# The first pair of heads rotated by VectorE alone, one reciprocal per pair of heads, and another order of TensorE's work

### What is the reference?

```python
q = input_embeds @ Wq.T + bq
k = input_embeds @ Wk.T + bk
v = input_embeds @ Wv.T + bv
q, k, v = (split_heads(q), split_heads(k), split_heads(v))
q, k = _apply_rope(q, k)             # q * cos + _rotate_half(q) * sin
scores = jnp.einsum('bhqd,bhkd->bhqk', q, k) * scale
attn = jax.nn.softmax(scores, axis=-1)
out = jnp.einsum('bhqk,bhkd->bhqd', attn, v)
return out.transpose(0, 2, 1, 3).reshape(B, S, NUM_HEADS * HEAD_SIZE) @ Wo.T + bo
```

### Which lines change?

Three things are changed together.

First, the first pair: the host gives the weights of q and k of pair 0 twice (`w0T`), once with the two halves of their rows swapped, and TensorE projects both. ScalarE evacuates the swapped product, VectorE reads the other one from PSUM, and VectorE writes the rotated rows of head 0 straight into the operands; head 1 still gets them by `spread`. The order of the loads and of the first projections changes with it, the second pair's k comes before its q, and some setting up moves from VectorE to GpSimd.

```diff
@@ sync, the loads and the prologue
-            sp.dma_start(wq, a["wqT"]).then_inc(ld_q, 16)
             sp.dma_start(xT[:, 0:S], a["xT"][:, 0:S]).then_inc(ld_q, 16)
+            sp.dma_start(w0[:], a["w0T"]).then_inc(ld_q, 16)
+            sp.dma_start(cos[:], a["cos"]).then_inc(ld_cos, 16)
+            sp.dma_start(b0[:], a["b0T"]).then_inc(ld_b0, 16)
+            sp.dma_start(sin[:], a["sin"]).then_inc(ld_rope, 16)
...
-            for k in range(2):
-                sp.wait_ge(e_done, k + 1)
+            for k in (1, 0):
+                sp.wait_ge(rope0_whole, k + 1)
+                sp.wait_ge(aug0, 2 * k + 2)
+                sp.wait_ge(e_done, PRO_ENTRIES - 1 - k)
                 swap(k)
-            sp.wait_ge(aug_zero, 2)
-            sp.wait_ge(rope0, 6)
-            spread(0, 0, old=False)
+            sp.wait_ge(memz[0], 1)
             spread(0, 1, old=False)
@@ tensor
             pe.wait_ge(ld_q, 32)
-            qk_pro("q", 0, ring[:, 0, :])
-            pe.wait_ge(ld_qk, 48)
-            qk_pro("k", 0, ring[:, 1, :])
+            qk_pro(w0[:, 0, :], in_ring(0)).then_inc(e_full, 1)
+            qk_pro(w0[:, 1, :], in_ring(1)).then_inc(qk0_full, 1)
+            qk_pro(w0[:, 2, :], (pE[:, 0, :], pE[:, 1, :])).then_inc(e_full, 1)
+            pe.wait_ge(e_done, 1)
+            qk_pro(w0[:, 3, :], in_ring(0)).then_inc(qk0_full, 1)
@@ vector
             for k in range(2):
+                dve.wait_ge(qk0_full, k + 1)
+                dve.scalar_tensor_tensor(qk_cos[:, k, :], ring[:, 1 - k, :], b0_f[:, 2 * k + 1:2 * k + 2], cos[:],
+                                         ALU.add, ALU.mult).then_inc(rope0, 1)
+                dve.wait_ge(ld_rope, 16)
                 dve.wait_ge(e_done, k + 1)
-                dve.tensor_tensor(qk_cos[:, k, :], qk_raw[:, k, :], cos[:], ALU.mult).then_inc(rope0, 1)
-            aug_ones(1)
+                dve.tensor_tensor(qk_swap[:, k, :], qk_swap[:, k, :], sin[:], ALU.mult).then_inc(rope0, 1)
+                dve.wait_ge(rope0, 2 * k + 2)
+                for b in BLOCKS[0]:
+                    to = (q_aug, k_aug)[k]
+                    dve.tensor_tensor(to[b:b + 32, 0, 0, :], qk_cos[b:b + 32, k, :], qk_swap[b:b + 32, k, :],
+                                      ALU.add).then_inc(aug0, 1)
             for k in range(2):
-                dve.wait_ge(swap_in[k], 32)
-                dve.tensor_tensor(qk_swap[:, k, :], qk_swap[:, k, :], sin[:], ALU.mult).then_inc(rope0, 1)
-            for k in range(2):
-                dve.wait_ge(rope0, 3 + k)
-                dve.tensor_tensor(qk_rope[:, k, :], qk_cos[:, k, :], qk_swap[:, k, :], ALU.add).then_inc(rope0, 1)
+                dve.tensor_tensor(qk_rope[:, k, :], qk_cos[:, k, :], qk_swap[:, k, :], ALU.add).then_inc(rope0_whole, 1)
```

```diff
-RECIP_AT = (5, 7)
+RECIP_AT = 3
...
-            def reciprocals(g, hp):
-                dve.wait_ge(out_copied, g * 2 + 2)
-                dve.reciprocal(recip[:, hp, :], o_sum[:, hp, :, DH]).then_inc(rec_done, 1)
+            def reciprocals(n, first=0, end=2):
+                dve.wait_ge(out_copied, 4 * n + 2 * end)
+                dve.reciprocal(recip[:, n % 2, first:end, :], o_sum[:, n % 2, first:end, :, DH]).then_inc(rec_done, end - first)
...
-                if g > 1 and half == 0:
-                    act.wait_ge(scaled, g - 1)
+                if g > 3 and half == 0 and g % 2 == 0:
+                    act.wait_ge(scaled, g - 2)
```

```diff
@@ odd_products
         if n + 2 < NB * PAIRS:
-            found.update({6: [("k", 0, n + 2)], 7: [("k", 1, n + 2)]})
+            found[4] = [("k", 0, n + 2), ("k", 1, n + 2)]
         if n + 1 < NB * PAIRS:
-            found[7] = [("v", 0, n + 1)] + found.get(7, [])
+            found[12] = [("v", 0, n + 1)]
     else:
         if n + 3 < NB * PAIRS:
-            found.update({1: [("q", 0, n + 3)], 7: [("q", 1, n + 3)]})
+            found[2] = [("q", 0, n + 3), ("q", 1, n + 3)]
         if n + 1 < NB * PAIRS:
-            found[12] = [("v", 1, n + 1)]
+            found[14] = [("v", 1, n + 1)]
@@ even_head, its first third
                 score(g, 0)
...
+                score(g, 1)
                 product(g - 1, 1, 5)
-                score(g, 1)
                 next_scores(g, 0)
                 score(g, 2)
...
-                product(g - 1, 1, 6, 7)
+                product(g - 1, 1, 6)
                 score(g, 3)
                 next_scores(g, 1)
+                product(g - 1, 1, 7)
                 score(g, 4)
+                projections(g, 4, 0, 1)
+                next_scores(g, 2)
+                projections(g, 4, 1, 2)
+                product(g, 0, 0)
+                score(g, 5)
...
@@ gpsimd, even heads
                     rotate_sin(n, 0)
+                    rotate_add(n, 0)
                     if g > 1:
                         scale(g - 2, 0)
-                    rotate_add(n, 0)
@@ scalar
-                    if s == 2 and g and g % 2 == 0:
+                    if s == 3 and g and g % 2 == 0:
                         copy_half(g - 1, 1)
-                    if s == 10:
+                    if s == 9 + g % 2:
                         copy_half(g, 0)
```

More of the change, by code:

```diff
@@ L107, in odd_entry, with spread_in @@
                 return ENTRY[g][s] + 1 + found.index((kind, half, n))
+def spread_in(n, h):
+    return n * 48 + 32 * h
 def slot_free(i):
@@ L144, in build @@
         bqk = sb("bqk", [P, 2, PAIRS], F32)
+        w0 = sb("w0", [P, 4, P], BF16)
+        b0 = sb("b0", [P, 4], BF16)
+        b0_f = sb("b0_f", [P, 4], F32)
         bvT = sb("bvT", [P, PAIRS], BF16)
@@ L238, in build @@
         ld_qk = sem("ld_qk")
+        ld_bias = sem("ld_bias")
+        ld_x = sem("ld_x")
         ld_v = sem("ld_v")
+        ld_cos = sem("ld_cos")
+        ld_b0 = sem("ld_b0")
+        bqk_done = sem("bqk_done")
         ld_rope = sem("ld_rope")
@@ L265, in build @@
         rope_done = [sem("rope_q_done"), sem("rope_k_done")]
+        qk0_full = sem("qk0_full")
         rope0 = sem("rope0")
+        aug0 = sem("aug0")
+        rope0_whole = sem("rope0_whole")
         w_split = sem("w_split")
@@ L404, in _ @@
                     maxima((g + 1) // 2 % 2, (g + 1) % 2)
+                if g % 2 == 0 and n > 1:
+                    turn_over(n - 2)
                 if g % 2 and n + 2 < NB * PAIRS:
@@ L484, in pv_mm, with qk_pro, in_ring @@
                 mm.then_inc(pv_done, 1)
-            def qk_pro(kind, n_p, to):
-                w = wq if kind == "q" else wk
+            def qk_pro(w, to):
                 for half in range(2):
-                    mm = pe.matmul(to[:, half * 512:half * 512 + 512], w[:, n_p * P:n_p * P + P],
-                                   xT[:, half * 512:half * 512 + 512], start=True, stop=True)
-                mm.then_inc(e_full, 1)
+                    mm = pe.matmul(to[half], w, xT[:, half * 512:half * 512 + 512], start=True, stop=True)
+                return mm
+            def in_ring(r):
+                return ring[:, r, 0:512], ring[:, r, 512:1024]
             pe.wait_ge(ld_q, 32)
-            qk_pro("q", 0, ring[:, 0, :])
-            pe.wait_ge(ld_qk, 48)
-            qk_pro("k", 0, ring[:, 1, :])
+            qk_pro(w0[:, 0, :], in_ring(0)).then_inc(e_full, 1)
[3 more added lines that the diff above has]
+            qk_pro(w0[:, 3, :], in_ring(0)).then_inc(qk0_full, 1)
             pe.wait_ge(ld_v, 16)
+            pe.wait_ge(e_done, 2)
             for half in range(2):
@@ L501, in _ @@
             mm.then_inc(e_full, 1)
[L502 to L506, removed]
+            pe.wait_ge(ld_qk, 32)
+            pe.wait_ge(rope0, 1)
+            qk_pro(wk[:, P:2 * P], in_ring(1)).then_inc(e_full, 1)
+            pe.wait_ge(e_done, 3)
+            qk_pro(wq[:, P:2 * P], (pE[:, 0, :], pE[:, 1, :])).then_inc(e_full, 1)
             for m in range(LEAD):
@@ L510, in _ @@
                     pe.wait_ge(max_done, KT)
+                    pe.wait_ge(e_done, PRO_ENTRIES - 1)
                     max_tr((PRO_ENTRIES - 1) % SLOTS, 0)
-                if m >= 2:
-                    pe.wait_ge(max_done, m - 1)
-                if m % KT == 0:
-                    pe.wait_ge(aug_in[m // KT], 32)
+                if m == 1:
+                    pe.wait_ge(e_done, PRO_ENTRIES - 2)
+                elif m == 0:
+                    pe.wait_ge(rope0, 3)
+                else:
+                    pe.wait_ge(max_done, m - 1)
+                if m == 0:
+                    pe.wait_ge(aug_zero, 1)
+                    pe.wait_ge(aug0, 4)
+                if m == KT:
+                    pe.wait_ge(aug_zero, 2)
+                    pe.wait_ge(aug_in[1], 32)
                 for half in range(2):
                     score_mm(m % 2, 0, m // KT, m % KT, half)
-            pe.wait_ge(ld_qk, 64)
+            pe.wait_ge(ld_x, 16)
             def fixed_row():
@@ L616, in even_head @@
                     projections(g, 2)
-                product(g - 1, 1, 6, 7)
+                product(g - 1, 1, 6)
                 score(g, 3)
```

(139 more changed lines are left out.)

63 lines of the change are left out of this document (28 added, 35 removed).

### Where does the old version spend its time?

One profiled execution on the slowest core, in us unless ns is written; L12 is line 12 of the kernel. 1 busy time (PEld: TensorE's weight loads), 2 busy tenths in 40 slices (PEclk: granted clock), 3 DMA queues, 4 the chain that ended last, 5 costly groups with the idle time before them and its releaser, 6 DMA issues.

```text
span 876.6 us, 20803 instructions
## 1 busy us (share of the span) xinstructions
PE 841.5 (96%) x8058; PEld 527.4 (60%) x8058; DVE 786.0 (90%) x1129; ACT 695.0 (79%) x1429; POOL 628.2 (72%) x396
## 2 busy tenths in 40 slices
PE   3979999999999999999999999999998999999997
PEld 1245555555555555555555555555566798888886
DVE  5969999999999999999999999999987767777876
ACT  3469999999999999999999999999997333333230
POOL 2577888988888888888889898887751445343544
PEclk9989999999999999999999999999999999999999
DMA  5243323323333333323333243232312233322233
GB/s 166 54 144 94 77 65 72 71 65 71 78 82 72 71 66 76 66 66 77 76 78 78 65 77 67 65 77 64 77 28 63 98 97 111 110 88 77 69 108 122
DMA packets 80228, 70.72 MB, mean 81 GB/s; under 512 B 53506, under 2 KB 57858, under 8 KB 80002
## 3 DMA queue, kind: packets, MB, share of 16 engines
q1 hardware_dynamic: 80130, 69.39, 32.5%
HBM read 22.86 MB, written 2.23 MB: 29 GB/s over the span
## 4 chain that ended last, share of the span: by engine, by line
POOL 43%; PE 26%; issue 18%; DVE 5%; DMA 3%; ACT 2%; SPq 2%; POOLq 0%; DVEq 0%; ACTq 0%
POOL qk_rope L1190 13%; POOL qk_cos L1179 13%; POOL qk_swap L1183 7%; POOL qk_raw L1172 7%; PE ring L732 5%; PE pE L732 5%; PE pO L766 4%; PE pE L766 4%; POOL stage L1166 3%; PE pE L570 2%; PE ring L454 2%; DVE nmax L843 2%; PE ring L541 1%; DMA qk_aug<-qk_aug 1%; PE pO L482 1%
## 5 line engine op out<-in xcount | busy, mean ns | idle before, releaser
L843 DVE TENSOR_REDUCE nmax<-ring 128x1 bf16<-128x1024 f32 x512 | 600.7, 1219 | 25.6 <-PE ring L454 18.5
L1120 ACT ACTIVATE prob<-pE 128x512 bf16<-128x512 f32 x1024 | 558.1, 708 | 13.6 <-PE pE L570 12.5
L570 PE MATMUL pE<-qk_aug 128*128 128x512 bf16 x1024 | 354.8, 382 | 8.1 <-DMA qk_aug<-nmax_t 5.5
L454 PE MATMUL ring<-qk_aug 128*128 128x512 bf16 x1024 | 310.9, 386 | 11.4 <-DMA qk_aug<-qk_rope 6.8
L482 PEld LDWEIGHTS pO<-vt,prob 128*128 128x128 bf16 x4096 | 209.0, 98 | 122.1 <-ACT o_sum L1086 12.0
L482 PE MATMUL pO<-vt,prob 128*128 128x65 bf16 x4096 | 245.4, 194 | 0.4 <-ACT o_sum L1086 0.4
L1183 POOL TENSOR_TENSOR qk_swap<-qk_swap,sin 128x1024 bf16<-128x1024 bf16 x62 | 131.5, 2122 | 76.0 <-DMA qk_swap<-qk_raw 76.0
L570 PEld LDWEIGHTS pE<-qk_aug 128*128 128x128 bf16 x1024 | 99.0, 97 | 102.2 <-ACT prob L1120 44.7
L1179 POOL TENSOR_TENSOR qk_cos<-qk_raw,cos 128x1024 bf16<-128x1024 bf16 x62 | 131.6, 2123 | 21.1 <-DVE qk_rope L838 12.2
L1190 POOL TENSOR_TENSOR qk_rope<-qk_cos,qk_swap 128x1024 bf16<-128x1024 bf16 x62 | 131.6, 2123 | 9.4 <-POOL qk_swap L1183 5.6
L454 PEld LDWEIGHTS ring<-qk_aug 128*128 128x128 bf16 x1024 | 86.7, 98 | 60.7 <-DVE nmax L843 14.1
(11 more groups left out here) (159 smaller groups left out, 788.4 us busy)
## 6 DMA issues: line engine op xcount, KB each, us to landing
qk_swap<-qk_raw SPq DMA_DIRECT2D x128, 128.0 KB, 2.3
qk_aug<-qk_rope SPq DMA_DIRECT2D x128, 128.0 KB, 2.3
arena<-gates SPq DMA_DIRECT2D x64, 256.0 KB, 4.9
out_dram<-sum SPq DMA_DIRECT2D x7, 256.0 KB, 2.3
raw_w<-in_w_upT SPq DMA_DIRECT2D x4, 384.0 KB, 3.8
qk_aug<-nmax_t SPq DMA_DIRECT2D x64, 2.0 KB
xtok<-in_xtok SPq DMA_DIRECT2D x1, 1024.0 KB
nmax_t<-nmax SPq DMA_TRANSPOSE x63, 2.3
```

Source lines behind the costliest of these rows:

```text
L454: mm = pe.matmul(ring[:, r, half * 512:half * 512 + 512], q_aug[:, par, h, q * P:q * P + P], k_aug[:, par, h, half * 512:half * 512 + 512] ...
L570: pe.matmul(pE[:, at % SLOTS, :], k_aug[:, g // 2 % 2, g % 2, s % 8 * P:s % 8 * P + P], q_aug[:, g // 2 % 2, g % 2, s // 8 * HALF:s // 8 * ...
L843: dve.tensor_reduce(nmax[:, hp, q:q + 1], ring[:, r, :], AX.X, ALU.max, negate=True).then_inc(max_done, 1)
L1120: act.activation(prob[:, s % PBUF, :], pE[:, at % SLOTS, :], ACT.Exp, scale=SCALE).then_inc(e_done, 1)
```

### How fast was the old version?

| what | value |
|---|---|
| median of three runs | 876.23 us (876.0 to 877.44) |
| the profiled execution, its own time | 878.37 us |
| its span | 876.6 us |
| granted TensorE clock over the span | 0.995 |
| TensorE busy | 841.5 us (96%) |
| VectorE busy | 786.0 us (90%) |
| ScalarE busy | 695.0 us (79%) |
| GpSimd busy | 628.2 us (72%) |

### What was predicted before the run?

The prediction took the prologue as a serial chain and the loop as without slack on ScalarE, VectorE and TensorE. 876.2 less 4.0 (start) less 1.5 (loop) gave 870.7 us, between 866 and 876.5.

### Did it help?

About level: a run takes 0.46% more time than it did.

| what | before | after |
|---|---|---|
| median of six runs | 876.12 us (875.46 to 877.84) | 881.2 us (878.94 to 882.85) |
| the profiled execution, its own time | 878.37 us | 878.94 us |
| its span | 876.6 us | 877.2 us |
| granted TensorE clock over the span | 0.995 | 0.99 |

The changed kernel is slower: ratio 1.0046, 95% interval 1.0026 to 1.0067, or 5.1 us by the medians. The profiled execution of the changed kernel is the fastest of its six, and that of the kernel before (878.37 us) is slower than all of its six, so the two traces show far less of the loss than the medians.

A forecast was written before the change was run, and what follows sets the result against it.

The forecast's parts named there:

- The start: Prologue: both transfers leave the serial path, first maximum 4.7 us earlier, 0.7 given back for crowded transfers and loads: 4.0 us gained.
- The loop: Loop: half of 52 reciprocals per 500 us disappear, but ScalarE has no free time; with the new order 1.5 us gained.
- The way to the other side that was named, TensorE's new order: Loop: both projection halves behind one exponential hold one back 0.25 us in 32 pairs, 8 us, giving 880; slower 0.13.

### Why was the prediction wrong?

Forecast were 870.7 us and a gain; measured were 881.2 us and a loss of 5.1 us.

**The main cause: GpSimd adds q's rotation ahead of scaling the finished head.** On a kernel that has the new prologue, the new order and room for two pairs but one reciprocal per head, this one exchange of two instructions took the time from 873.35 to 880.36 us, 7.0 us, nearly all of the 7.9 us by which the whole change lies above that kernel. On the changed kernel itself, with its joined reciprocals, undoing the exchange (with the transpose in its old place, which costs nothing by itself) gave 4.8 us back. The prediction didn't price it: it called ScalarE, VectorE and TensorE full and never mentions the GpSimd line of the diff, though GpSimd is busy for 85.47 of 100 us in the loop. GpSimd has little to spare. In each pair of heads it forms one loop with the swapping and spreading transfers: product of q, addition, bias of k, transfer of k's halves, product of k, addition, transfer of the rotated rows, and behind it on the same queue the transfer of the next q's halves, which the next product waits for. Its order before and after, in the timeline of GpSimd (start us, us; first the kernel of 873.35 us, which has the old order, then the kernel after):

```profile
492.91 2.12 POOL L1226 TENSOR_TENSOR qk_swap<-qk_swap,sin 128x1024 bf16<-128x1024 bf16 x1 [2.36 <-DMA qk_swap<-qk_raw]
494.99 1.04 POOL L1208 TENSOR_TENSOR stage<-o_sum,recip 128x512 bf16<-128x512 f32 x1
496.00 2.13 POOL L1233 TENSOR_TENSOR qk_rope<-qk_cos,qk_swap 128x1024 bf16<-128x1024 bf16 x1
498.10 1.12 POOL L1215 TENSOR_SCALAR qk_raw<-qk_raw,bqk 128x1024 bf16<-128x1024 bf16 x1
...
511.87 2.13 POOL L1226 TENSOR_TENSOR qk_swap<-qk_swap,sin 128x1024 bf16<-128x1024 bf16 x1 [1.63 <-DMA qk_swap<-qk_raw]
```

```profile
81.83 2.12 POOL L1227 TENSOR_TENSOR qk_swap<-qk_swap,sin 128x1024 bf16<-128x1024 bf16 x1 [1.87 <-DMA qk_swap<-qk_raw]
86.40 2.12 POOL L1234 TENSOR_TENSOR qk_rope<-qk_cos,qk_swap 128x1024 bf16<-128x1024 bf16 x1 [2.45 <-DMA qk_aug<-qk_aug]
88.47 1.05 POOL L1209 TENSOR_TENSOR stage<-o_sum,recip 128x512 bf16<-128x512 f32 x1
...
479.60 2.12 POOL L1227 TENSOR_TENSOR qk_swap<-qk_swap,sin 128x1024 bf16<-128x1024 bf16 x1 [1.63 <-DMA qk_swap<-qk_raw]
481.89 2.12 POOL L1234 TENSOR_TENSOR qk_rope<-qk_cos,qk_swap 128x1024 bf16<-128x1024 bf16 x1 [0.17 <-POOL qk_swap L1227]
483.97 1.04 POOL L1209 TENSOR_TENSOR stage<-o_sum,recip 128x512 bf16<-128x512 f32 x1
484.99 1.12 POOL L1216 TENSOR_SCALAR qk_raw<-qk_raw,bqk 128x1024 bf16<-128x1024 bf16 x1
...
499.55 2.12 POOL L1227 TENSOR_TENSOR qk_swap<-qk_swap,sin 128x1024 bf16<-128x1024 bf16 x1 [2.42 <-DMA qk_swap<-qk_raw]
...
518.72 2.13 POOL L1227 TENSOR_TENSOR qk_swap<-qk_swap,sin 128x1024 bf16<-128x1024 bf16 x1 [1.64 <-DMA qk_swap<-qk_raw]
```

With the scaling in between, the product's result is ready when the addition comes, and the transfer of the other rows has mostly landed: from the product's start to the bias's start it takes 5.19 us (498.10 less 492.91). Without it the addition waits 0.17 us for the product in each pair, and the bias of k starts 0.2 us later (5.39 us, 484.99 less 479.60). That is small, but the whole loop has little room. At its shortest, with nothing late, it takes 18.96 us in the old order (492.91 to 511.87) and 19.17 in the new (499.55 to 518.72), and an undisturbed pair of heads takes 19.46 us on ScalarE, so the spare time falls from 0.5 to 0.3 us. Where the transfer is late the exchange costs more, since the scaling now comes behind the wait and no longer inside it: at the same place in the first pairs, behind the same load of weights, the addition waited 1.23 us with the scaling first (at 85.73 us) and 2.45 us in the kernel after (at 86.40), which is the 1.04 us of the scaling and the 0.17 us on top.

q's own rotation ends earlier in the new order of an undisturbed pair (4.41 us behind the product's start instead of 5.22). It is k's rotation, behind the scaling, that ends later, and the rotated rows are sent only when both are there. TensorE's wait for them rises from 1.7 us in 500 to 4.9 with this exchange alone and to 7.0 in the changed kernel. Not every pair is stopped: one that isn't takes 19.46 us from first maximum to first maximum in the kernel before the change (200.33 to 219.79) as in the kernel after (220.07 to 239.52). Of the 31 intervals between the first exponentials of successive pairs, 20 are under 19.5 us in the trace of the 873.35 us kernel and 11 with the exchange; the loss is made of such single stops. The exchange as the cause is shown by the run; this account of how it acts is read from the traces.

A transfer of these 128 KB took 2.3 us from issue to landing in both kernels. By the page "DMA: Bandwidth & Descriptors" of the Trainium skill (Anatomy of one DMA), one costs about 2.0 us and its bytes by 436 GB/s, an estimate of 2.3 us here; that is written of a transfer issued by GpSimd, and this trace agrees with it for one of SyncE. The page "Perfetto Trace Analysis" of the Trainium skill (Identifying the Most-Contended Engine) takes the engine with the highest occupancy as the one to optimize first. The occupancy pointed to ScalarE, at 99 of 100 us in the loop; the measured loss came from an engine at 85, through a chain of waits.

**The start: 4.0 us of gain expected; right.** The forecast counted VectorE's work ahead of the first maximum as 7.2 us and so put that maximum at 14.0 us, 4.7 us earlier; it came at 14.59 us, 4.1 us earlier. VectorE's work took 7.9 us: each addition on 32 partitions 0.7 us and not 0.6, and the other operations 0.05 to 0.1 us more than forecast. GpSimd's rotation of the second pair, expected to start about 1 us earlier, started 2.0 us later (16.66 instead of 14.68 us) and still ended 3.0 us earlier (29.15 instead of 32.13), as its wait of 4.92 us for the swapped halves was gone. With the prologue alone the kernel took 872.2 us, 5.1 us less than the kernel before timed beside it (2.8 to 6.7 us by the interval).

**The loop: 1.5 us of gain expected for reciprocals and order together; this step failed.** It is the term that was wrong in sign: the loop lost 7.8 us without the new prologue (885.08 against 877.28 us) and 9.0 us with it (881.2 against 872.2). The reciprocals did fall by 3.8 us in 500, and ScalarE had no use for it, as argued: an undisturbed pair takes the same 19.46 us with them and without, 41 instructions of ScalarE that mostly start 0.48 to 0.49 us apart (0.27 us behind a copy of 260 columns). But the prediction counted reciprocals as work only and not as something waited for: joined, with the scaling kept first, the reciprocal held GpSimd back for 9.2 us in 500, and the kernel took 876.4 instead of 873.35 us. That cost, 3.1 us, doesn't add to the 7.0 us of the addition first, since with the addition ahead the reciprocal is ready in time (the kernel after shows no wait for it); both together, with the late transpose, cost 7.9. Step by step, from the prologue alone: 872.2 us, with TensorE's order 873.35, with the joined reciprocals 876.4, with the addition first and the later transpose 881.2. The transpose's place alone cost nothing (872.89 against 873.35 us).

**The way to the other side that was named, TensorE's new order, at 880 us: nearly the right time for the wrong reason.** Its reason was an exponential held back by 0.25 us in each of 32 pairs, 8 us. With that order, the new prologue and everything else as it was but for the room, the kernel took 873.35 us against 872.2: 1.2 us, not clear of noise. Beside GpSimd's new order and the joined reciprocals it costs more: with TensorE's old order in the changed kernel the time was 878.3 us instead of 881.2, 2.9 us less, and those intervals do not overlap. That is still not 8 us, and no pair loses it regularly, as the undisturbed pair of 19.46 us shows. In a kernel with room for one pair only, the same order took 878.7 us, because ScalarE's earlier copies then wait for GpSimd's scaling (4.8 us in 500); the changed kernel doesn't have that wait. That the total came out near 880 us is luck for this rival.

**What stays open.** Stops were also seen with the old order of GpSimd, in the kernel before too. Those of the first pairs stand behind loads of expert weights on the same queue; why a single transfer lands late once these are done, the traces don't say. Why late rows cost more in TensorE's new order was read from one stop in the trace, where a k projection stands behind the score that waits and ScalarE waits 2.21 us for it; no run isolates that.

### What carries over to other kernels?

An engine at 85% can set the pace if its instructions and transfers form a loop about as long as the busiest engine's (here 19.0 to 19.2 us of 19.46); price every reordering on it. Independent work between a product and the sum that reads it is not in the way: here a scaling of 1.04 us hid 0.17 us of dependency and part of the landing of a transfer, and moving it away cost 7 us. Before joining small operations into a later one, ask who waits for the result; and test a part on a base that has the change's buffers, or a wait that the change never had will answer instead.

### What did the runs show of the hardware?

The clock column of the profile can mislead at a start. From 15 to 35 us it says 1.00 for the kernel before, 0.80 for the kernel after and 0.57 with the prologue alone (PEclk is the third number from the end; first the kernel before, then the prologue alone):

```profile
15.00:35.00 20.00, 14.84 (x36) 2.72 (x36) 16.34 (x15) 1.55 (x4) 12.20 (x6) 1.00 0.41 105
```

```profile
15.00:35.00 20.00, 17.41 (x45) 3.84 (x46) 18.63 (x16) 4.33 (x10) 15.33 (x9) 0.57 0.40 105
```

It looks as if the shorter start had cost the clock. The matmuls say otherwise. In the kernel before, four of 512 columns took 1.86 us at 17.61 us and a pair of them 1.03 us at 4.71 us; at 31.73 us a pair takes 0.61. With the prologue alone four take 1.02 us at 13.59 us already. First a row of the kernel before, then two with the prologue alone:

```profile
31.73 0.61 PE L454 MATMUL ring<-qk_aug 128*128 128x512 bf16 x2 [0.38 <-DVE nmax L843]
```

```profile
10.51 0.60 PE L507 MATMUL pE<-xT,wqkv 128*128 128x512 bf16 x2 [0.49 <-ACT vt L1133]
...
13.59 1.02 PE L472 MATMUL ring<-qk_aug 128*128 128x512 bf16 x4 [2.47 <-DVE qk_aug L868]
```

So the kernel before ran at the lower level, 1.2 GHz, until about 31 us. Its trace has no clock record ahead of that time, and what has no record is shown as 1.00; the clock of 0.995 over its span leaves that stretch out. The kernels with the shorter start reached 2.4 GHz earlier, at 8.5 us with the prologue alone and at 9.2 us in the kernel after, behind projections that followed one another closely, and fell back for a time. In the kernel after the lower level lasted from 12.6 to 22.8 us; it began while TensorE stood for 2.25 us before its first scores (13.49 us). With the prologue alone it lasted from 15.3 to 32.4 us, behind a stop of 2.47 us, the first four matmuls of scores and part of another stop, of 1.35 us.

From the first to the fifteenth maximum took 16.3 us in the kernel before (18.66 to 34.98), 16.1 us in the kernel after (14.59 to 30.71) and 17.4 us with the prologue alone (14.69 to 32.08). With the prologue alone the lower level lasted until 2.7 us after the first score for an exponential (29.70 us), and VectorE waited 0.91 us for TensorE ahead of the fifteenth maximum.
